# Attention recommender: turned rows ahead of the residual in last-layer steps, residual in the first head's bank of keys

**Profile.** One profiled execution on the slowest core, in us unless ns is written; L12 is line 12 of the kernel. 1 busy time (PEld: TensorE's weight loads), 2 busy tenths in 40 slices (PEclk: granted clock), 3 DMA queues, 4 the chain that ended last, 5 costly groups with the idle time before them and its releaser, 6 DMA issues.

```text
span 1193.2 us, 64917 instructions
## 1 busy us (share of the span) xinstructions
PE 1148.6 (96%) x28469; PEld 1042.0 (87%) x28469; DVE 904.2 (76%) x1693; ACT 890.4 (75%) x1459; POOL 424.6 (36%) x424
## 2 busy tenths in 40 slices
PE   5789999999999999999999999999999999999985
PEld 4688899999999999999999999999999999999974
DVE  2367777787887778788777888877788887778864
ACT  2567777877877787787778778878877887887753
POOL 6433424433433443343334334334433433442000
PEclk9899999999999999999999999999999999999988
DMA  3122212212221221222122122212212221221110
GB/s 81 48 52 51 59 45 53 59 46 53 57 55 46 53 59 44 54 58 55 46 53 58 45 53 59 53 48 53 57 46 53 59 53 48 53 57 44 29 27 10
DMA packets 42687, 60.67 MB, mean 51 GB/s; under 512 B 18432, under 2 KB 20120, under 8 KB 42652
## 3 DMA queue, kind: packets, MB, share of 16 engines
q1 hardware_dynamic: 30364, 34.96, 11.6%
q0 software_dynamic: 12288, 25.19, 8.3%
HBM read 26.53 MB, written 0.01 MB: 22 GB/s over the span
## 4 chain that ended last, share of the span: by engine, by line
PE 94%; DVE 2%; issue 1%; DMA 1%; SPq 1%; ACT 1%; ACTq 0%
PE keys_ps L472 36%; PE values_ps L497 20%; PE scores_ps L422 13%; PE out_ps L399 12%; PE out_ps L512 4%; PE values_ps L452 3%; PE out_ps L440 2%; PE values_ps L464 2%; SPq L320 1%; DMA blocks<-probsT 1%; DMA b_sb<-in_L_rec_b_dram 0%; DVE low L839 0%; PE keys_ps L573 0%; DVE probsT L858 0%; DVE input L823 0%
## 5 line engine op out<-in xcount | busy, mean ns | idle before, releaser
L352 POOL DMA_INDIRECT rows<-in_L_rec_emb_table_dram,ids_now x384 | 416.2, 1084 | 609.9 <-PE out_ps L512 510.1
L697 ACT COPY keys<-keys_ps 128x768 f32<-128x768 f32 x384 | 304.6, 803 | 102.0 <-PE keys_ps L472 82.5
L497 PE MATMUL values_ps<-wv_sb,input 128*128 128x128 f32 x2048 | 278.3, 279 | 2.3 <-ACT values L669 2.2
L497 PEld LDWEIGHTS values_ps<-wv_sb,input 128*128 128x128 f32 x2048 | 261.1, 192 | 8.0 <-ACT values L669 3.4
L472 PE MATMUL keys_ps<-high,mT_high 128*128 128x384 f32 x768 | 230.0, 381 | 12.1 <-DVE low L839 12.1
L472 PE MATMUL keys_ps<-high,mT_low 128*128 128x384 f32 x768 | 199.8, 342 | 0.0
L472 PE MATMUL keys_ps<-low,mT_high 128*128 128x384 f32 x768 | 199.2, 342 | 0.0
L714 ACT ACTIVATE probs<-centred 128x384 f32<-128x384 f32 x192 | 101.1, 527 | 119.4 <-DVE centred L814 119.4
L422 PEld LDWEIGHTS scores_ps<-keys,input 128*32 128x32 f32 x12288 | 157.2, 110 | 37.2 <-issue 17.9
L809 DVE TENSOR_REDUCE row_max<-scores_ps 128x16 f32<-128x384 f32 x192 | 106.7, 556 | 101.7 <-PE scores_ps L422 98.9
L839 DVE TENSOR_TENSOR low<-input,high 128x768 fp32r<-128x768 f32 x192 | 180.0, 938 | 3.4 <-ACT high L660 3.4
(11 more groups left out here) (90 smaller groups left out, 870.4 us busy)
## 6 DMA issues: line engine op xcount, KB each, us to landing
blocks<-probsT SPq DMA_DIRECT2D x512, 64.0 KB
rows<-in_L_rec_emb_table_dram,ids_now POOLq DMA_INDIRECT x384
w_sb<-in_L_rec_W_dram SPq DMA_DIRECT2D x1, 384.0 KB
x_int<-in_r_x_dram SPq DMA_DIRECT2D x1, 192.0 KB, 2.6
wq_sb<-in_L_rec_Wq_dram SPq DMA_DIRECT2D x1, 192.0 KB
wk_sb<-in_L_rec_Wk_dram SPq DMA_DIRECT2D x1, 192.0 KB
wv_sb<-in_L_rec_Wv_dram SPq DMA_DIRECT2D x1, 192.0 KB
cst<-consts_dram SPq DMA_DIRECT2D x1, 145.5 KB, 2.9
```

The costliest lines, as they stand in the source:

```text
L352: nc.gpsimd.indirect_dma_start(out=rows[:, s * GPS + k, :], out_offset=None, in_=emb_table, in_offset=bass.IndirectOffsetOnAxis(ap=ids_now ...
L497: last = nc.tensor.matmul(values_ps[:, (jt % TV) * E:(jt % TV + 1) * E], inputs[lay][:, p, jt * QB:(jt + 1) * QB, :].rearrange("p b f -> p ...
L697: copied = nc.scalar.copy(keys[:, h, :, :].rearrange("p b f -> p (b f)").rearrange("p (c n) -> p c n", c=2), keys_ps[:, h, :, 0:HALF])
```

**Timings so far.**

| what | us |
|---|---|
| median of 3 runs (lowest, highest) | 1193.29 (1191.59, 1193.64) |
| the profiled execution's own time | 1194.98 |
| its span | 1193.2 |
| TensorE busy (products) | 1148.6 (96%) |
| TensorE busy (weight loads) | 1042.0 (87%) |
| VectorE busy | 904.2 (76%) |
| ScalarE busy | 890.4 (75%) |
| GpSimd busy | 424.6 (36%) |
| chain of waits, TensorE's share of the span | 94% |
| one iteration (residual at 505.97 us to residual at 540.71 us in the chain) | 34.74 |

**Task.**

```python
ids = x + offsets                      # x: 2048 x 24
e = emb_table[ids]                     # 2048 x 24 x 128, float32
att = e
for l in range(3):                     # 2 heads of 64
    Q, K, V = att @ Wq[l], att @ Wk[l], att @ Wv[l]      # split into heads
    probs = softmax(einsum('bfhd,bghd->bhfg', Q, K))
    att = einsum('bhfg,bghd->bfhd', probs, V) + att
att_out = att.reshape(2048, 24 * 128) @ final_w
h = relu(e.reshape(2048, 24 * 128) @ W1 + b1)
h = relu(h @ W2 + b2)
return sigmoid(att_out + sigmoid(h @ W3 + b3))
```

**Change tried.** Steps of the last layer (`k % 3 == 0`) now begin with the turned rows on TensorE, then residual, scores, marks, keys. ScalarE copies the rows ahead of the residual. The residual is written to the first head's first bank of keys in place of `out_ps`, and the first keys product waits for the residual's copy. Some waits are left out: on the values' copy ahead of the attention product inside the loop, on the residual's copy ahead of that product and ahead of the turned rows, and on an earlier sum ahead of the residual.

```diff
-        residual_ps = out_ps[:, 0, 0:JT * F]
+        residual_ps = keys_ps[:, 0, 0, 0:JT * F]
...
             def operands_ready(i, k):
                 lay, p = at(k)
                 pe.wait_ge(blocks_done[lay], count(i, k, BLOCK_DMAS))
-                pe.wait_ge(values_copied[lay], count(i, k))
+
+                if isinstance(i, int):
+                    pe.wait_ge(values_copied[lay], count(i, k))
...
                     if turns(i0, k0):
                         pe.wait_ge(e_copied, times(i0, 2, k0 // L + 1))
-                    elif there(i0, k0):
-                        pe.wait_ge(residual_copied, count(i0, k0))
...
             def residual_ready(i, k):
                 i1, k1 = back(i - 1, k + 1, 0)
                 pe.wait_ge(att_done[LASTL - 1], count(i1, k1))
-                done = full_before(*back(i, k, 2))
-                pe.wait_ge(att_done[at(done[1])[0]], count(*done))
...
             def turn_rows(i, k):
                 done = full_before(*back(i, k, 2))
-                if there(i, k):
-                    pe.wait_ge(residual_copied, count(i, k))
-                elif done:
+                if done:
                     pe.wait_ge(att_done[at(done[1])[0]], count(*done))
...
                     keys_product(i, k, 0)
+                if turns(i, k):
+                    turn_rows(i, k)
                 if lay == LASTL and there(i, k):
                     residual_ready(i, k)
                     residual_products(i, k)
...
                     mark_products(i, k)
-                if turns(i, k):
-                    turn_rows(i, k)
...
                 if there(i, k) and not first:
+                    if lay == LASTL:
+                        pe.wait_ge(residual_copied, count(i, k))
                     pe.wait_ge(low_done[lay], count(i, k))
                     keys_product(i, k, 0)
...
                     copy_values(i1, k1, 1)
+                for n, s in enumerate(turns(i, k)):
+                    copy_rows(i, s, n)
                 if lay == LASTL and there(i, k):
                     copy_residual(i, k)
...
                     copy_marks(i, k)
-                for n, s in enumerate(turns(i, k)):
-                    copy_rows(i, s, n)
```

**Forecast.** TensorE was taken to bound the kernel where the change acts. Reordering at about 0 to +4 us, against some 3 us saved by waits left out, gave 1192 us, range 1185 to 1199.

**Outcome.** The edit cost 4.4% of the run time.

| | before | changed |
|---|---|---|
| median of 4 runs, us (lowest, highest) | 1192.44 (1188.46, 1193.64) | 1244.89 (1241.79, 1246.35) |
| ratio, 95% interval | | 1.0443 (1.041 to 1.0475) |
| profiled execution, its span | 1194.98, 1193.2 | 1241.79, 1240.0 |

The account below looks back on a forecast made before the run.

Parts of the forecast that it names:

- the first: Whole kernel: TensorE bounds it, so only its order, product changes or waits move the end, unless another engine becomes late.
- TensorE's own price of the reordering: TensorE in last-layer steps: reordering nets -0.01 to +0.06 us a half iteration, about 0 to +4 us in all.
- the saving: Turned rows on TensorE, moved behind the values: about 0.67 us instead of 0.81 us, saving 0.14 us.
- the keys' surcharge: Keys on TensorE, now behind the marks instead of the turned rows: they gain 0.13 to 0.20 us of time.
- The waits left out: TensorE: about three fewer waits a half iteration, net of one added, save an estimated 0.05 us each half, some 3 us.
- The idle time of ScalarE: ScalarE before the exponentials: its idle time takes up most of the delay from scores coming 0.7 us later.
- The way to a slower kernel that was named: Delay not absorbed reaches the last keys copy: 0.15 us more each half iteration, about 1202 us.

Follow-up runs that it names:

- both long holds: Changed kernel and kernel before, each with gathers held until TensorE issued the scores of the step behind the turned rows: 1195.12 us and 1195.67 us.

**Why the prediction was wrong.**

The main cause of the measured 52 us: the embedding gathers, which GpSimd issues as soon as TensorE has turned the previous rows, start 0.48 us behind the end of the turned rows (504.20 us against 503.72 us). Before the change the keys followed the rows, and the first gathers ran under large products. Now the residual and the scores follow, the scores 64 small loads and products in 0.8 us, and they break off while the gather is issued. Holding the gathers until the next step's scores were through, with order, bank and waits as changed, brought the kernel from 1244.89 to 1195.12 us (from 1.0443 to 1.0015 of the kernel before). The other way round, the kernel before took 1217.68 us (1.0198) when only its gathers were moved so that they reached scores of the last-layer steps.

- The step that failed is the first: "only what changes TensorE's own order, its changes between kinds of product, or its waits can move the end, unless another engine becomes late". Here another engine became early. The turned rows were priced as six products, and what their end releases was left out. The start of the gathers was put at nothing without a reason, and it cost about 50 of the 52 us. The profile before had the release in plain sight, GpSimd's waits for the turned rows (us in total, times, longest):

```profile
POOL rows L352 <- PE out_ps L512: 510.1, 61, 12.6
```

- TensorE's own price of the reordering was put at -0.01 to +0.06 us a half iteration, and held: in the loop iteration without gathers the changed kernel takes 34.69 us and the kernel before 34.62 us, so +0.035 us a half. Of its two terms the saving was right, as the turned rows took 0.66 us (0.67 forecast, 0.81 before); the keys' surcharge was a little too small, as the twelve keys behind the marks took 2.31 us against 2.09 us, 0.22 us more where 0.13 to 0.20 us were forecast.
- The waits left out were to give 3 us, an estimate that no row gave. With bank and waits changed and the order kept, the ratio to before was 1.0011 (0.9996 to 1.0026): no gain. A wait whose semaphore was raised long before is worth next to nothing in this kernel.
- The idle time of ScalarE was to take up most of the delay of the scores, and did: in the iteration without gathers, the time from the values to the following scores was 3.09 and 3.10 us in both orders. The way to a slower kernel that was named, a delay of 0.15 us a half that reaches the last keys copy, for 1202 us, was not what happened: the largest part of the loss, 0.55 us in the first half of an iteration and 0.67 us in the second, lies in the small products of the last-layer steps themselves. Late ends of the scores did pass on through ScalarE's keys and values copies, but the gathers made those ends late.
- The rivals of the cause were tried: the bank and waits alone, in the old order, took 1196.02 us (1.0011 of the kernel before), and with the gathers held the old and the new order took 1195.67 and 1195.12 us. That gathers do harm only where they meet block transfers was ruled out too: without the middle layer's transfers the changed kernel still took 1241.12 us, and its scores still broke off.

**What to carry to other kernels.**

When a product moves, list every engine that its semaphore releases, and look at what will run when each starts; here an engine off the critical path that started earlier cost 52 us. If a kernel issues indirect DMAs from GpSimd during a loop with short products, give their release an explicit place and measure it: a hold that ended at the marks left 1250.42 us, one that ended a step's scores later 1195.12 us. A loop's last iteration, in which a prefetch has ended, is a free experiment: compare its length with the others before building anything.

**What the runs showed of the hardware.**

Some of TensorE's small products slow down while GpSimd issues indirect DMAs. In the last-layer steps the last load ahead of the first break starts 0.13 to 0.36 us after the first gather's start, while that gather's first data packets appear 1.6 to 1.7 us after it (without the middle layer's transfers the DMA share is 0.00 up to 505.75 us, with a gather from 504.20 us and a break from 504.67 to 504.84 us), so there it is the issue, not the gathered data. For the next step's scores, which later gathers of the set meet, issue and data were not told apart. The Trainium skill, page "DMA: Bandwidth & Descriptors", section "SWDGE vs HWDGE vs iDMA", says that for such a DMA a GpSimd core computes the descriptors and writes them to rings in SBUF before an engine moves any bytes; the order in time of the trace, packets 1.6 to 1.7 us behind the start, agrees, but no run here shows that these writes are what TensorE meets. Page "SBUF — State Buffer" of the Trainium skill, section "SBUF: two separate sides", says that only VectorE and GpSimd contend for engine ports and that TensorE never waits on anyone there. In this kernel TensorE did lose time, and the measurement decides: scores of 0.78 us became 1.08 us under a gather with no DMA traffic in flight. Whether they wait for an engine port or for something else, such as TensorE's supply of instructions, no run here tells.

Not every small product suffers. The 64 attention products took 1.08 us with or without a gather over them, and the middle layer's scores kept 0.64 us of loads in the five kernels whose gathers fall on them, the kernel before and both long holds among them. What sets them apart from the other scores was not tried. Nor was it found why, with the gathers held only until the marks, the end of the next step's scores reached VectorE 1.36 and 1.59 us behind the last load (means of the two halves) in place of 0.3 us.
